# First attention beside a second one: the maxima of the second half of the heads are taken in rounds 0 to 2 of the exponentials

### What is the reference?

```python
s1 = jnp.einsum('bhqd,bhkd->bhqk', q1, k1) * scale + causal
s2 = jnp.einsum('bhqd,bhkd->bhqk', q2, k2) * scale + causal
a1 = jax.nn.softmax(s1.astype(jnp.float32), axis=-1).astype(q1.dtype)
a2 = jax.nn.softmax(s2.astype(jnp.float32), axis=-1).astype(q1.dtype)
aw = a1 - lam_full * a2
attn = jnp.einsum('bhqk,bhkd->bhqd', aw, v) * (1.0 - LAMBDA_INIT)
...
x = _layernorm(x + _L0_attn_ref(x, ...), axis=-1)
x = _layernorm(x + _L0_xattn_ref(x, ctx_1024, ...), axis=-1)
x = _layernorm(x + _L0_ffn_ref(x, ...), axis=-1)
```

### Which lines change?

In batches 2 and 3 the maxima stage keeps only the first 12 of its 24 steps, with packmax and mx of the first half. All steps of the back but the last three are dealt out among these maxima; two of the three come after packmax, then mx, then the last one. The other 12 steps of maxima go into rounds 0, 1 and 2 of attention13, four to a round, in the same two pairs of banks as the transposed scores. Their packmax is at the end of round 2 and their mx in round 3, where before they stood at the end of the stage and in round 1. Batches 0 and 1, whose order is made by other functions, keep theirs. Nothing is computed otherwise.

```diff
--- before.py
+++ after.py
@@ -99,14 +99,16 @@
         values = f_(b, ("pv", g - 1)) if g else []
         values += f_(b, ("ot", g - 2)) if g > 1 else []
         values3 = k_(k, ("pv3", g - 2)) if g > 1 else []
+        later = f_(b, *[("max", NMAX // 2 + 4 * g + i) for i in range(4)]) if g < 3 else []
         if g == 0:
-            order += scores[:1] + transposed + scores[1:] + f_(b, ("sTb", g))
+            order += scores[:1] + transposed + scores[1:] + later[:2] + f_(b, ("sTb", g)) + later[2:]
         elif g < G1:
-            order += transposed + values3 + scores + f_(b, ("sTb", g)) + values
+            order += transposed + values3 + later[:1] + (f_(b, ("mx", 1)) if g == 3 else []) + scores + later[1:2] + f_(b, ("sTb", g)) + later[2:3] + values + later[3:]
         else:
             order += values + values3
         order += k_(k, ("pt3", g - 1)) if g else []
-        order += f_(b, "att2", ("mx", 1)) if g == 1 else []
+        order += f_(b, "att2") if g == 1 else []
+        order += f_(b, ("packmax", 1)) if g == 2 else []
     return order
 
 
@@ -154,23 +156,17 @@
 
 def maxima_beside(b, steps, ahead):
 
-    order = f_(b, "ctx") + ahead + f_(b, ("max", 0)) + f_(b, ("max", 1), ("max", 2), "energy", "exp2")
-    n, rest = 3, len(steps)
-    while n < NMAX:
-        m = -(-(NMAX - n) // max(rest, 1))
-        if steps:
+    half = NMAX // 2
+    order = f_(b, "ctx") + ahead + f_(b, ("max", 0)) + f_(b, ("max", 1), "energy", "exp2")
+    n, rest = 2, len(steps) - 3
+    while n < half:
+        m = -(-(half - n) // max(rest, 1))
+        if rest > 0:
             order += steps.pop(0)
             rest -= 1
-        for i in range(n, min(n + m, NMAX)):
-            order += f_(b, ("max", i))
-            if i == NMAX // 2 - 1:
-                order += f_(b, ("packmax", 0))
-            if i == NMAX // 2 + 2:
-                order += f_(b, ("mx", 0))
+        order += f_(b, *[("max", i) for i in range(n, min(n + m, half))])
         n += m
-    for step in steps:
-        order += step
-    return order + f_(b, ("packmax", 1))
+    return order + f_(b, ("packmax", 0)) + [x for step in steps[:-1] for x in step] + f_(b, ("mx", 0)) + [x for step in steps[-1:] for x in step]
 
 
 def rounds3(b):
```

### What does the profiler show before the change?

One profiled execution on the slowest core, in us unless ns is written; L12 is line 12 of the kernel. 1 busy time (PEld: TensorE's weight loads), 2 busy tenths in 40 slices (PEclk: granted clock), 3 DMA queues, 4 the chain that ended last, 5 costly groups with the idle time before them and its releaser, 6 DMA issues.

```text
span 911.3 us, 12096 instructions
## 1 busy us (share of the span) xinstructions
PE 730.6 (80%) x4431; PEld 469.0 (51%) x4431; DVE 444.4 (49%) x1020; ACT 319.6 (35%) x672; POOL 270.3 (30%) x280
## 2 busy tenths in 40 slices
PE   3768788986778999887899986888797569999940
PEld 1524233344534556744555665677686436666620
DVE  4587665547675345777544434445523422222114
ACT  1265444523313662312566311555530012222210
POOL 5130000017322334207632214656522131111034
PEclk8789999997888999988899996999997769999985
DMA  9500003200000000000000006000034221111023
GB/s 306 183 14 3 9 3 141 79 16 24 6 3 1 3 2 1 13 1 26 1 4 2 1 0 208 24 0 1 1 139 163 80 59 47 47 42 40 24 63 98
DMA packets 33081, 42.70 MB, mean 47 GB/s; under 512 B 3872, under 2 KB 26016, under 8 KB 32768
## 3 DMA queue, kind: packets, MB, share of 16 engines
q1 hardware_dynamic: 30240, 34.36, 11.1%
q0 software_dynamic: 2640, 7.21, 2.6%
q10 hardware_dynamic: 144, 0.36, 0.1%
HBM read 26.98 MB, written 14.55 MB: 46 GB/s over the span
## 4 chain that ended last, share of the span: by engine, by line
PE 57%; DVE 20%; ACT 9%; POOL 6%; issue 5%; DMA 2%; DVEq 0%; POOLq 0%; SPq 0%; ACTq 0%
PE psS L1038 9%; DVE negmX L1140 5%; PE psK L958 5%; PE psK L1056 4%; PE psK L904 3%; PE psA L811 3%; PE psS L760 2%; ACT P3Y L1613 2%; PE psS L705 2%; PE psK L941 2%; PE psS L757 2%; POOL yg L1771 2%; PE psS L958 2%; PE psS L730 2%; PE psS L799 1%
## 5 line engine op out<-in xcount | busy, mean ns | idle before, releaser
L1038 PE MATMUL psS<-ew,xeT 128*128 x184 | 85.8, 610 | 0.6 <-issue 0.6
L1140 DVE TENSOR_REDUCE negmX<-psS 128x4 f32<-128x1024 f32 (+1 forms) x62 | 73.7, 1218 | 8.3 <-PE psS L760 7.7
L1538 ACT ACTIVATE PTX<-psS 128x1024 f32<-128x1024 f32 x66 | 65.8, 1042 | 25.2 <-PE psS L786 24.4
L1729 POOL TENSOR_TENSOR rbY<-rbY,rope3s 128x512 f32<-128x512 f32 x30 | 38.2, 1272 | 98.0 <-ACT rbY L1601 98.0
L1461 DVE TENSOR_TENSOR hid<-sil,psS 128x512 f32<-128x512 f32 x23 | 15.8, 687 | 102.7 <-PE psS L1038 97.8
L1737 POOL TENSOR_TENSOR rc3Y<-sm3Y,neg 128x4 f32<-128x4 f32 x24 | 24.3, 1012 | 121.5 <-ACT P3Y L1613 121.5
L1613 ACT ACTIVATE P3Y<-psK,mx3Y 128x128 f32<-128x128 f32 x84 | 34.2, 419 | 61.0 <-DVE mx3Y L1310 61.0
L1038 PEld LDWEIGHTS psS<-ew,xeT 128*128 128x128 f32 x184 | 35.9, 196 | 36.6 <-issue 35.6
L904 PE MATMUL psK<-nTY,wq 128*128 128x256 f32 x160 | 46.0, 439 | 2.4 <-ACT P3Y L1613 2.4
L1717 POOL TENSOR_TENSOR rstd<-var,neghalf 128x2 f32<-128x2 f32 x8 | 5.6, 704 | 141.4 <-DVE var L1208 141.2
L1763 POOL DMA_INDIRECT xg<-xs_dram,gidx x23 | 21.8, 947 | 83.7 <-PE psA L1025 80.3
(11 more groups left out here) (441 smaller groups left out, 1651.7 us busy)
## 6 DMA issues: line engine op xcount, KB each, us to landing
ew<-in_e SPq DMA_DIRECT2D x24, 512.0 KB, 7.3
xs_dram<-zrow SPq DMA_DIRECT2D x1, 8192.0 KB, 26.5
y_dram<-ysb SPq DMA_DIRECT2D x23, 128.0 KB, 1.7
wq<-in_w3q SPq DMA_DIRECT2D x1, 2048.0 KB, 10.0
wo<-in_w3o SPq DMA_DIRECT2D x1, 2048.0 KB, 8.2
out<-acc SPq DMA_DIRECT2D x8, 128.0 KB, 1.8
xTsX<-in_xT SPq DMA_DIRECT2D x3, 256.0 KB, 2.7
xsX<-in_x SPq DMA_DIRECT2D x3, 256.0 KB, 2.9
```

What stands on the lines that cost most here:

```text
L1038: last = mm(psS[:, i % 2, lo // 2:lo // 2 + F], xeT[:, i % 2, k * P:(k + 1) * P], w[:, lo + k * F:lo + (k + 1) * F], start=(k == 0), stop= ...
L1140: empty(v.tensor_reduce(fr(b).negm[:, half, t, :, s, j:j + pairs], two(banks.of(name)).rearrange("p (a j k) -> p a j k", a=2, j=pairs), AX ...
L1538: empty(a_.activation(F.PT[:, (3 * g + c) % PTN, :], two(banks.of(name)), ACT.Exp, scale=HD1 ** -0.5), name)
L1729: p_.tensor_tensor(S.rb[:, i], S.rb[:, i], rope3s[:, 1, :].unsqueeze(1).broadcast_to([P, 2, T]), ALU.mult)\
```

### How long did it take before?

| | |
|---|---|
| median of 3 runs | 912.88 us (911.83 to 913.04) |
| the profiled execution, own time | 913.04 us |
| its span | 911.3 us |
| PE busy | 730.6 us (80%), mean granted clock 0.903 |
| PEld busy | 469.0 us (51%) |
| DVE busy | 444.4 us (49%) |
| ACT busy | 319.6 us (35%) |
| POOL busy | 270.3 us (30%) |
| chain that ended last | PE 57%, DVE 20%, ACT 9%, POOL 6%, issue 5%, DMA 2% |
| batch 2: maxima stage, start and end | 241.5 and 284.0 us |
| batch 2: rounds 0 and 1, then 2 to 7 | from 284.0, from 298.4 us |
| batch 3: maxima stage, start and end | 394.0 and 445.8 us |
| batch 3: rounds 0 and 1, then 2 to 7 | from 445.8, from 460.0 us |

### What happened to the run time?

The kernel now needs 0.55% less time.

The changed kernel takes 908.3 us, the kernel before 912.83 us in runs beside it; the ratio of the two is 0.9945 (95% interval 0.9926 to 0.9964), 5 us faster; the two medians are 4.5 us apart. The profiled execution took 908.09 us, its span is 906.3 us, where it was 911.3.

A forecast was written before the change was run, and what follows sets the result against it. The prediction took TensorE to bound the steady rounds, and mutual TensorE and VectorE waits to slow the maxima stages. Savings of 6 us in batch 2 and 2.5 in batch 3 summed to 8.5, giving 904.4 us, range 898 to 911.

The forecast's parts named there:

- Step 1: Rounds 0 to 2, batches 2 and 3: moved maxima cost TensorE some 9 us per batch; VectorE's 14.6 us should hide.
- Step 2: Batch 2's maxima stage: 27.5 us in place of 42.5, 15 saved; maxima reaching QT late cost 1.5 us of wait.
- Step 3: Batch 2's rounds: 0 and 1 have 3 us of idle TensorE to give and grow some 4.5, round 2 by 3.2.
- Step 4: Batch 3: 11 us saved in the maxima stage, 8.5 lost in the rounds, 2.5 net.
- Step 5: Whole kernel: 6 us saved in batch 2 and 2.5 in batch 3 sum to 8.5 us, giving 904.4.
- The strongest other side: TensorE waits 2 us more in each of six rounds, GpSimd holds batch 3's stage at 45: 916 us; slower 0.08.

### Why was the prediction right in its direction and near in its sum, and where its terms were off?

**The main cause of the measured 5 us.** All of the gain is in batch 2. Its maxima stage, with 12 of 24 steps left in it, takes 26.9 us in place of 44.2, and rounds 0 to 3, into which the other 12 went, take 37.5 in place of 28.3: 8.0 us saved in the two profiles. In the old stage TensorE and VectorE waited for each other over two pairs of banks (each about 33 us busy of 44), and TensorE's waits for the reductions of the maxima were 11.0 us; in the new stage they are 3.6. A moved step cost 1.4 us there (17.2 by 12) and costs 0.8 in the rounds (9.2 by 12), where VectorE had room (9.6 us busy of 28.3). With the changed order in batch 2 alone the kernel took 0.9939 of the time before (0.9906 to 0.9971), as the whole change did (0.9945); in batch 3 alone 1.0011 (0.999 to 1.0031).

**Step 1, the moved steps cost TensorE some 9 us a batch, and VectorE's part hides: right.** With those steps left out, rounds 0 to 3 lost 8.6 us in batch 2 and 9.2 in batch 3, and at full clock 8.5 us of TensorE's busy time. VectorE's 14.6 us (12 reductions of 1.22) hid for the most part: it is busy 24 to 25 us in 37.5. TensorE's waits for its reductions in batch 2's rounds were 3.6 us, and those for exponentials fell by 1.9.

**Step 2, batch 2's stage would save 15 us, less 1.5 us of wait for the maxima that DMAs carry late into the operand of the transposed scores: too little by 2.** The forecast let the old stage end at 284.0 us. By that mark the old stage was 42.5 us and the new one, with the wait in it, 26.9: 15.6 us shorter, where 13.5 were forecast. With the old stage, too, counted to the first transposed scores (44.2 us) the saving is 17.2, and 16.5 by the means over all seven profiles. The wait was 1.0 us, behind 3 us of issues in a row.

**Step 3, rounds 0 and 1 would take in 3 us of idle TensorE, and rounds 0 to 2 grow by 7.7: the size came out by luck, the mechanism didn't.** By the forecast's mark the old rounds 0 to 3 were 29.96 us, from 284.0 to 313.96, and the new ones 37.54: 7.6 more. The 9.2 counted from the first transposed scores leave out 1.6 us of scores of the attention beside at half the clock, which stood ahead of them. But the idle time wasn't filled. TensorE's idle time in rounds 0 and 1 was 2.7 us (11.80 less 9.11) and is 2.9 (17.46 less 14.56), in rounds 0 to 3 3.2 and 4.4: waits for ScalarE went, and waits for VectorE's reductions came, since maxima and transposed scores now take turns in the same two pairs of banks.

**Step 4, batch 3 would save 11 us in its stage and 2.5 in all: wrong in size.** The stage became 7.3 us shorter, the rounds 7.2 longer, 0.1 in all. There was less to win: in batch 3's old stage TensorE waited 5.4 us for the reductions of the maxima, in batch 2's 11.0. And what was left out is that GpSimd's queue, 29.5 us of work, has to pass the stage in series: ten projections at 2.63 us and 5.05 us of scatters ran there with gaps of at most 1 us, and filled the 31.3 us from the first of them to round 0. With the scatters moved away the stage was 2.8 us shorter behind the change, and 0.5 us in the order before. So GpSimd's queue became a bound of the stage, though not its only one, as 5.05 us of queue were worth 2.8. This was in the prediction only as the condition of its other side.

**Step 5, the sum: 8.5 us forecast, 5 measured.** Up to batch 3's round 4 the profiled executions are 7.9 us apart. That this is near 8.5 is luck: batch 2 saved 8.0 where 6 were forecast, batch 3 0.1 where 2.5 were, and the two errors cancel. The 3 us from there to the measured 5 come from something that wasn't a term. The remaining 435 us of identical steps took 2.9 us longer behind the change, and 2.8 of it is one output projection of 64 matmuls: 14.06 us at a clock of 1.00, 16.88 us where the clock was 0.50 for its first 5.7 us. In every profile TensorE had waited in a chain of small VectorE and GpSimd steps ahead of it. Three profiles of seven show the long form, all three with the change in batch 2; but the kernel with the late maxima left out, which has it too, shows the short one. So a low clock is shown as the place of the missing 3 us in this pair of profiles. Why the changed kernel met it, and whether it does in most executions, is open. The mean clock of an execution doesn't settle it: the changed kernel took 904.24 us at 0.918 and 909.62 at 0.907, but the kernel before took 911.75 at 0.905 and 917.55 at 0.904. And ahead of the first changed step the seven profiles are up to 4.7 us apart in identical steps.

The Trainium skill, TensorE: Matmul & The Clock Gate, "Part 1: The HAM clock gate", says that the gate's window is free-running and that the gate follows how busy the array has been, so that the same kernel can meet it otherwise from run to run. The trace agrees in that the same 64 matmuls took 14.06 or 16.9 us in different kernels; no run here has two profiles of one kernel.

**The strongest other side, TensorE waiting 2 us more for reductions in each of six rounds and batch 3's stage at 45 us, 916 us in all: half of it came.** Its own terms, 12 and 4.2 us on 904.4, make 920.6 and not 916. Batch 3's stage came out at 44.5 us (51.8 less 7.3), through GpSimd. The waits for reductions came too, but small: 3.6 us over all of batch 2's rounds in place of 6, with 1.9 us less of waits for exponentials, and the rounds grew no more than forecast.

### What carries over to other kernels?

When work is moved out of a stage, price the stage by the engine that leads it afterwards, each engine's own queue laid end to end, and not by the work taken away: here 12 steps less gave 17.2 us beside four projections and 7.3 us beside ten. Work that goes into a stretch bound by TensorE costs its full TensorE time (8.5 us of 8.6 to 9.2), so only what VectorE or a wait cost at the old place is won. A gain of 1% can be moved by a third when the clock of an unchanged stretch falls otherwise (2.8 us of 8 here), and identical steps ahead of the change differed by up to 4.7 us from profile to profile. So compare the traces from the first changed step to the last one before the difference is explained.

### What did the runs show of the hardware?

VectorE's small casts and subtractions between SBUF tensors (64 columns wide) take 0.2 us each in batch 2, but in batch 3, beside GpSimd's unbroken queue, three of five in a row took up to six times that (start, us, what, after):

```profile
421.31 0.67 DVE L1144 CAST mpartX<-negmX 128x64 bf16<-128x64 f32 x1
422.01 0.23 DVE L1145 TENSOR_TENSOR mresX<-negmX,mpartX 128x64 f32<-128x64 f32 x1
422.27 1.14 DVE L1146 CAST mpartX<-mresX 128x64 bf16<-128x64 f32 x1
423.44 1.22 DVE L1147 TENSOR_TENSOR mresX<-mresX,mpartX 128x64 f32<-128x64 f32 x1
424.69 0.19 DVE L1148 CAST mpartX<-mresX 128x64 bf16<-128x64 f32 x1
```

GpSimd's own instructions at that time:

```profile
420.66 1.27 POOL L1725 TENSOR_TENSOR rbY<-rbY,rope3s 128x512 f32<-128x512 f32 x1
422.07 1.29 POOL L1729 TENSOR_TENSOR QK3Y<-raY,rbY 128x512 f32<-128x512 f32 x1
423.32 1.26 POOL L1725 TENSOR_TENSOR rbY<-rbY,rope3s 128x512 f32<-128x512 f32 x1
```

Each slow one of VectorE began inside one of them and ended within 0.1 us of its end. The Trainium skill, SBUF — State Buffer, "SBUF: two separate sides", says that a GpSimd instruction and some of VectorE's, among them those with two inputs in SBUF, take a shared pair of ports as a lock for the whole instruction, and that the other waits. The trace agrees, with 1.22 us against 0.22 for the same subtraction and 1.14 against 0.20 for the same cast. TensorE's wait behind these five was 2.8 us in batch 3's stage; in batch 2's there was none.
